# First modulation gate from split float32r products, and stage semaphores reused

### Which function is being tuned?

```python
m = silu(mod) @ w_ada + b_ada                     # w_ada: 256 x 2304, float32
sh_msa, sc_msa, g_msa, sh_mca, sc_mca, g_mca, sh_mlp, sc_mlp, g_mlp = split(m, 9)
x = x + window_attention(ln(x) * (1 + sc_msa) + sh_msa) * g_msa
x = x + topk_cross_attention(ln(x) * (1 + sc_mca) + sh_mca, context) * g_mca   # top 16 of 1601 scores
x = x + swiglu(ln(x) * (1 + sc_mlp) + sh_mlp) * g_mlp
# the second block: self attention, cross attention and a GELU layer, with two gates of its own
```

### What was edited?

The gate of the window attention (gate 0) is computed otherwise. VectorE splits its 256 columns of `w_ada` and `silu_bc` into a high part of 12 bits and the rest, typed float32r, with nine operations. TensorE multiplies high by high, high by low and low by high, each as two products of 64 rows, one on each half of the array, into two banks, and VectorE adds both. The splits stand in VectorE's program between `silu_bc` and the copies of the context banks. Their scratch space is `v_sb`, whose memset on GpSimd now waits for them. Besides this the semaphores of each attention are given back after it, and the SyncE program of the output projection that follows sets them to zero ahead of its prefetch, so the next attention uses the same numbers.

```diff
+SPLIT = 2.0 ** 12 + 1.0
...
+        def stage_sem(name):
+            used.append(stage.enter_context(nc.semaphore(name)))
+            return used[-1]
...
-                    nc.gpsimd.memset(v_sb[:, :, :, :], 1.0)
...
+                    pool.wait_ge(split_ok, 3)
+                    nc.gpsimd.memset(v_sb[:, :, :, :], 1.0)
...
+                    pe.wait_ge(split_ok, 3)
+                    pe.wait_ge(ctx_ok[0], 4)
+                    pe.wait_ge(ctx_ok[1], 4)
+                    pairs = [(k, a, b) for k in range(CB) for a, b in ((silu_hi, gate_hi), (silu_hi, gate_lo), (silu_lo, gate_hi))]
+                    for g in range(1):
+                        for n, (k, a, b) in enumerate(pairs):
+                            for half in range(2):
+                                quad = slice(half * P // 2, (half + 1) * P // 2)
+                                nc.tensor.matmul(ps[:, 2 + g // 2 + 2 * half, (g % 2) * C:(g % 2) * C + C], a[quad, k, :], b[quad, k, g, :],
+                                                 start=(n == 0), stop=(n == len(pairs) - 1), tile_position=(half * P // 2, 0))
                     for g, (wn, _, i) in enumerate(GATES):
+                        if g < 1:
+                            continue
...
+                    dve.wait_ge(s_ok, 1)
+                    dve.wait_ge(ada_in, 32)
+                    for k in range(CB):
+                        nc.vector.scalar_tensor_tensor(gate_u[:, k, :, :], gate_w[:, k, :, :], SPLIT, gate_w[:, k, :, :], ALU.mult,
+                                                       ALU.subtract).then_inc(split_1, 1)
+                    nc.vector.scalar_tensor_tensor(silu_u, silu_bc[:, :, :], SPLIT, silu_bc[:, :, :], ALU.mult, ALU.subtract
+                                                   ).then_inc(split_1, 1)
+                    for k in range(CB):
+                        dve.wait_ge(split_1, k + 1)
+                        nc.vector.scalar_tensor_tensor(gate_hi[:, k, :, :], gate_w[:, k, :, :], SPLIT, gate_u[:, k, :, :], ALU.mult,
+                                                       ALU.subtract).then_inc(split_1, 1)
+                    dve.wait_ge(split_1, 3)
+                    nc.vector.scalar_tensor_tensor(silu_hi, silu_bc[:, :, :], SPLIT, silu_u, ALU.mult, ALU.subtract).then_inc(split_1, 1)
+                    for k in range(CB):
+                        dve.wait_ge(split_1, k + 4)
+                        nc.vector.tensor_tensor(gate_lo[:, k, :, :], gate_w[:, k, :, :], gate_hi[:, k, :, :].bitcast(F32), ALU.subtract
+                                                ).then_inc(split_ok, 1)
+                    dve.wait_ge(split_1, 6)
+                    nc.vector.tensor_tensor(silu_lo, silu_bc[:, :, :], silu_hi.bitcast(F32), ALU.subtract).then_inc(split_ok, 1)
                     for g in range(4):
...
-                        nc.vector.tensor_tensor(gates[:, g, :], src, gate_rows[:, g, :], ALU.add)
+                        nc.vector.tensor_tensor(gates[:, g, :], src, gate_rows[:, g, :], ALU.add).then_inc(split_1, 1)
+                    for g in range(1):
+                        dve.wait_ge(split_1, 7 + g)
+                        nc.vector.tensor_tensor(gates[:, g, :], ps[:, 4 + g // 2, (g % 2) * C:(g % 2) * C + C], gates[:, g, :], ALU.add)
...
-             o_ps, o_read, o_step) = (sem(f"{pfx}_{n}") for n in (
+             o_ps, o_read, o_step) = (stage_sem(f"{pfx}_{n}") for n in (
...
                 def _(sp):
+                    for number in used:
+                        sp.sem_clear(number)
+                    used.clear()
                     prefetch(sp)
...
         window_attention("win")
+        stage.close()
         out_project(0, w_o, "so", 0, nothing)
...
```

More of the change, by code:

```diff
@@ L20 @@
 BF16 = mybir.dt.bfloat16
+F32R = mybir.dt.float32r
 U8 = mybir.dt.uint8
@@ L103, in sem @@
             return ctx.enter_context(nc.semaphore(name))
+        stage = ExitStack()
+        used = []
+        def stage_sem(name):
+            used.append(stage.enter_context(nc.semaphore(name)))
+            return used[-1]
         x_res = sb("x_res", [P, NT, C])
@@ L135, in build @@
         mask_u8 = sb("mask_u8", [1, CTX], U8)
+        gate_parts = sb("gate_parts", [P, 2, CB, 1, C], F32R)
+        silu_parts = sb("silu_parts", [P, 2, CB, P], F32R)
         ln_stats = sb("ln_stats", [P, NT, 6])
@@ L198, in setup @@
             rows = tok[0:N_COLUMNS, 15, 0:P]
+            mask_put = sem("set_mask_put")
+            gate_w = w_ada0.rearrange("p k (i c) -> p k i c", c=C)[:, :, 2:3, :]
+            gate_hi, gate_lo = (gate_parts[:, i, :, :, :] for i in range(2))
+            silu_hi, silu_lo = (silu_parts[:, i, :, :] for i in range(2))
+            gate_u = v_sb[:, :, :, :].rearrange("p t h d -> p (t h d)")[:, 0:CB * C].rearrange("p (k g n) -> p k g n", k=CB, g=1)
+            silu_u = v_sb[:, :, :, :].rearrange("p t h d -> p (t h d)")[:, 1536:1536 + CB * P].rearrange("p (k n) -> p k n", k=CB)
+            split_ok, split_1 = sem("set_split"), sem("set_split_1")
             gate_rows = work[:, 0:len(GATES) * C].rearrange("p (g n) -> p g n", g=len(GATES))
@@ L204, in setup @@
             ctx_ok = [sem("set_ctx_ok0"), sem("set_ctx_ok1")]
-            mask_put = sem("set_mask_put")
             w_in = sem("set_w")
@@ L697, in attention @@
             (loaded0, loaded1, v_ready, a_ready, a_read, m_step, parts_ok, mT_ok, mT_out, mrow_in, st_ok, p_ok, pv_ok, acc_out, o_ps, o_read,
-             o_step) = (sem(f"{pfx}_{n}") for n in (
+             o_step) = (stage_sem(f"{pfx}_{n}") for n in (
                  "loaded0", "loaded1", "v_ready", "a_ready", "a_read", "m_step", "parts", "mT", "mT_out", "mrow_in", "st", "p", "pv",
@@ L702, in attention @@
             if mask:
-                mask_in = sem(f"{pfx}_mask_in")
+                mask_in = stage_sem(f"{pfx}_mask_in")
             def steps(eng, emit):
@@ L983, in topk_attention @@
             (loaded0, loaded1, v_ready, a_ready, scanned, copied, t_step, m_step, parts_ok, mT_ok, mT_out, mrow_in, thr_ok, marks_d,
-             marks_a, st_ok, p_ok, pv_ok, acc_out, o_ps, o_read, inverse, o_step, counted, kept) = (sem(f"{pfx}_{n}") for n in (
+             marks_a, st_ok, p_ok, pv_ok, acc_out, o_ps, o_read, inverse, o_step, counted, kept) = (stage_sem(f"{pfx}_{n}") for n in (
                  "loaded0", "loaded1", "v_ready", "a_ready", "scanned", "copied", "t_step", "m_step", "parts", "mT", "mT_out",
@@ L1449, in redo_selection @@
             (loaded, v_ready, a_ready, a_read, t_step, marked, marks_ok, m_step, parts_ok, mT_ok, mT_out, mrow_in, st_ok, p_ok,
-             pv_ok, acc_out, o_ps, o_read, o_step, unit_done) = (sem(f"redo_{n}") for n in (
+             pv_ok, acc_out, o_ps, o_read, o_step, unit_done) = (stage_sem(f"redo_{n}") for n in (
                  "loaded", "v_ready", "a_ready", "a_read", "t_step", "marked", "marks_ok", "m_step", "parts", "mT", "mT_out",
```

### What does the profiler show before the change?

One profiled execution on the slowest core, in us unless ns is written; L12 is line 12 of the kernel. 1 busy time (PEld: TensorE's weight loads), 2 busy tenths in 40 slices (PEclk: granted clock), 3 DMA queues, 4 the chain that ended last, 5 costly groups with the idle time before them and its releaser, 6 DMA issues. The chain is left out here.

```text
span 3968.7 us, 68667 instructions
## 1 busy us (share of the span) xinstructions
PE 3316.3 (84%) x18773; PEld 1431.3 (36%) x18774; DVE 2865.7 (72%) x9799; ACT 2387.0 (60%) x3844; POOL 122.5 (3%) x244
## 2 busy tenths in 40 slices
PE   6667588888888888838968999999985999999979
PEld 5445233333333333315542322222333233333346
DVE  3436899999998999834257888787865777777731
ACT  1232688778787888811125777777762666666641
POOL 0001000000000000001000000000010000000011
PEclk6757798889888999968977999999997999999989
DMA  4422100000000000000041000000003000000000
GB/s 137 158 80 73 56 11 13 9 9 15 10 9 9 9 16 9 1 10 26 1 156 38 17 9 16 16 16 16 16 1 121 15 22 14 14 14 14 15 1 22
DMA packets 85313, 120.83 MB, mean 30 GB/s; under 512 B 13120, under 2 KB 70570, under 8 KB 84493
## 3 DMA queue, kind: packets, MB, share of 16 engines
q1 hardware_dynamic: 79853, 111.65, 9.1%
q10 hardware_dynamic: 5152, 5.71, 0.5%
HBM read 67.11 MB, written 49.69 MB: 29 GB/s over the span
## 5 line engine op out<-in xcount | busy, mean ns | idle before, releaser
L919 DVE TENSOR_REDUCE part_max<-ps 128x1 f32<-128x1024 f32 (+1 forms) x1024 | 1086.4, 1102 | 218.7 <-PE ps L788 210.3
L887 ACT ACTIVATE work<-ps 128x512 f32<-128x512 f32 (+1 forms) x1856 | 1046.7, 595 | 320.4 <-PE ps L804 274.2
L804 PE MATMUL ps<-q_stack,k_stack 99*128 99x512 bf16 (+1 forms) x1856 | 663.3, 389 | 45.7 <-ACT work L887 30.9
L788 PE MATMUL ps<-k_stack,q_stack 97*128 97x512 bf16 (+1 forms) x2048 | 561.5, 367 | 50.2 <-DMA k_stack<-k_rows 42.9
L1208 ACT ACTIVATE work<-ps 128x512 f32<-128x512 f32 (+1 forms) x832 | 465.3, 600 | 195.9 <-PE ps L1106 195.1
L817 PE MATMUL ps<-work,v_head 128*32 128x512 f32 (+1 forms) x3712 | 537.8, 610 | 0.0
L1103 PE MATMUL ps<-q_stack,k_stack 99*128 99x512 bf16 (+1 forms) x832 | 348.4, 419 | 127.9 <-ACT work L1208 119.3
L1268 DVE MAX8 cand<-scratch 128x8 f32<-128x80 f32 (+1 forms) x2560 | 416.8, 228 | 45.8 <-ACT scratch L1192 35.3
L1268 DVE MAX8 cand<-hT 128x8 f32<-128x80 f32 (+1 forms) x2560 | 421.3, 227 | 22.6 <-ACT hT L1192 22.6
L804 PEld LDWEIGHTS ps<-q_stack,k_stack 99*128 99x128 bf16 (+1 forms) x1856 | 154.6, 97 | 698.9 <-ACT work L887 599.0
L1082 PE MATMUL ps<-k_stack,q_stack 97*128 97x512 bf16 (+1 forms) x1024 | 234.4, 355 | 138.5 <-ACT scratch L1192 62.3
(11 more groups left out here) (212 smaller groups left out, 3292.4 us busy)
## 6 DMA issues: line engine op xcount, KB each, us to landing
q_stack<-q_rows SPq DMA_DIRECT2D x64, 384.0 KB, 3.6
q_rows<-work SPq DMA_DIRECT2D x32, 384.0 KB, 2.5
k_stack<-k_rows SPq DMA_DIRECT2D x32, 384.0 KB, 4.4
k_rows<-work SPq DMA_DIRECT2D x28, 384.0 KB, 2.5
k_stack<-k_rows SPq DMA_DIRECT2D x33, 300.2 KB, 4.0
q_rows<-work SPq DMA_DIRECT2D x32, 256.0 KB, 2.9
k_rows<-work SPq DMA_DIRECT2D x28, 256.0 KB, 2.9
q_stack<-max_T SPq DMA_DIRECT2D x386, 1.0 KB
```

What stands on the lines that cost most here:

```text
L788: last = nc.tensor.matmul(ps[:, bank + (k0 - lo) // 512, 0:w], q_stack[0:A_ROWS, e, q:q + P], k_stack[0:A_ROWS, e, k0:k0 + w], start=True, ...
L804: nc.tensor.matmul(out, k_stack[0:B_ROWS, e, u * P:u * P + w], q_stack[0:B_ROWS, e, c * QC:(c + 1) * QC], start=True, stop=True).then_inc( ...
L887: act.activation(probs[0:w, slot_of(e, c, u), :], ps[0:w, bank_of(e, c, u), :], ACT.Exp).then_inc(p_ok, 1)
L919: nc.vector.reduce_max(part_max[:, c % 2, a:a + 1], s, axis=AX.X).then_inc(a_read, 1)
```

### How fast was the old version?

| | |
|---|---|
| Runs | 3965.09, 3966.62, 3977.03 us |
| Profiled execution: its own time | 3970.18 us |
| Its span in the trace | 3968.7 us |
| Granted TensorE clock, mean | 0.896 of full speed |
| Busy | PE 84%, VectorE (DVE) 72%, ScalarE (ACT) 60%, GpSimd (POOL) 3% |
| Setup: context transposes restart, modulation products, gate products, first layer norm starts | 27.7, 29.7, 55.3, 63.8 us |
| Second modulation weight (`w_ada1`): issued at, time to landing | 5.63 us, 16.1 us |
| Granted clock from 29.6 to 55.2 us, from 55.2 to 61.5 us | 0.50, 0.72 |

### What was expected?

Only the setup's own chain, in the first 64 us of a 3969 us span, was taken to count. Splits 3.5, last addition 0.4 and gate products 0.6 made 4.5 us slower: likeliest 3971 us, range 3963 to 3979.

### Did it help?

Run time went down by 1.5%.

The kernel after took 3910.91 us (median of 4 runs, 3901.37 to 3914.49), the timed kernel before 3969.33 us in its 4 runs. The ratio is 0.9847, with a 95% interval of 0.9823 to 0.9871: 1.5% faster, 58 us, where 4.5 us slower had been forecast.

A forecast was written before the change was run, and what follows sets the result against it.

The forecast's parts named there:

- Nine splits on the path that releases PE: Setup, between silu_bc and VectorE's context bank copy: nine 256-column operations at 0.35 to 0.4 us add about 3.5 us.
- Gate products: Setup, first gate on PE: twelve single-pass half-array products replace four float32 instructions of 1.25 us, adding 0 to 1.2 us.
- Last addition: Setup, VectorE after the gate products: the addition of the second half, behind a wait, adds 0.4 us.
- The memset of `v_sb` and the zeroing of semaphores: On GpSimd and SyncE, both idle in their stages: the late memset and the semaphore clears cost nothing.
- The repeated unit: Repeated selection: new gate rounding could unflag the one unit, worth at least 54 us, giving about 3915 us; chance 3%.

### Why was the prediction wrong?

The forecast was 3971 us, 4.5 us above the kernel before, within 3963 to 3979; the kernel after took 3910.9 us. The main cause of the measured 58 us is a unit of the top-k attention that the timed build of the kernel before (the program that gave the times before) selected again and the kernel after did not. The stage took 87.8 us with it and 23.8 us without, 64 us apart. With one unit flagged by hand, a new build of the kernel before took 3966.4 us, level with the timed one (ratio 0.9991, 0.9976 to 1.0006). The runs leave the change no part in this. The kernel before, built anew without any edit, had no repeated unit either and took 3905.6 us, and against that build the change makes no difference that can be measured (medians of nine runs each: 3909.6 us after, 3908.4 us before).

Point by point:

- *Nine splits on the path that releases PE, 3.5 us.* Right in kind and 0.4 us too high. PE restarted 3.12 us later (30.85 against 27.73 us). The float32 operations of 256 columns took 0.42 us each and followed each other every 0.34 us. The Trainium skill, "VectorE: DVE Perf Modes", section on the TRN2 errata, gives (N + 151) / 0.96 ns for a float32 addition of two tensors, checked there at 512 and 2048 columns; an estimate by it is 424 ns at 256 columns. The subtractions of two tensors in the trace took 418 ns, which agrees.
- *Gate products, 0 to 1.2 us longer: the new ones 1.2 us with the halves of the array overlapping, the float32 gate that they replace 1.25 us.* The sum was in the range, 1.16 us longer, but by luck, as both sizes were too low. The twelve half-array products took 1.57 us (58.47 to 60.04 us). The 1.25 us was a fifth of all five gates, an average over both levels of the clock; the four float32 instructions of the first gate began at the low level and took 1.85 us (55.27 to 57.12 us). So the new gate was 0.28 us shorter. The sixteen float32 instructions behind it took 5.84 us in place of 4.40 us, because the clock rose later in this execution. That is not the change's alone: in seven kernels with the setup of before, the twenty instructions took from 6.2 to 7.5 us.
- *Last addition, 0.4 us.* Right, 0.41 us; it moved the operation behind it by 0.34 us. The terms measured 3.12 + 1.16 + 0.34 = 4.62 us, and the setup ended 4.69 us later. Over the traces that is a middle value: the first layer norm started at 68.48 and 67.69 us in the two builds of the kernel after, and between 63.43 and 65.28 us in the six kernels whose setup is that of before.
- *The memset of `v_sb` and the zeroing of semaphores cost nothing.* No run shows a cost. With the semaphore part alone the kernel took 3905.6 us, as the plain text of before built anew did.
- *The repeated unit, named as the strongest way to the other side, 3915 us without it, at 3%.* Its price was near: at least 54 us were forecast for the unit and 64 us measured, and the kernel after took 3911 us. The chance of it was the step that failed. It was argued from how exact the new gate is, as if only the arithmetic of the change could move a flag. The runs show that the flag was not fixed by the text of the kernel: with gate 0 in float32 the unit stayed away (3917.8 us), with only the semaphores changed too (3905.6 us), and with nothing changed as well (3905.6 us). The work under a data-dependent branch in the timed kernel before should have been taken as a property of that build, which another may lack.

Which unit it was can be read from the trace: ahead of the repeated selection the engines loaded nine head flags and then four unit flags of that head, which is head 8 and its fourth unit, number 35 (counted from 0, four units a head). With unit 38 forced they loaded ten and three. By the reference's formulas the closest 16th and 17th score lie in unit 38, so a tie there was not what flagged the timed build, and the run in which unit 38 could not be flagged by its count could say nothing of it. That a tie of two scores is behind it at all was argued and not shown.

Open: what in the timed build of the kernel before, or in the values that it worked on, flags unit 35, and by which of the tests. It is not the list of instructions, which is the same in both builds, and it does not vary from run to run. Whether the two builds had the same inputs and the same places and content in memory, no run shows.

### What carries over to other kernels?

Where a kernel branches on its data, count the passes of the branch in both traces before explaining a difference: here one pass more was worth 64 us, fourteen times the 4.7 us by which the setup ended later. The loads of the flags ahead of the branch say which pass it was. If unlike edits all give the same gain, build the unedited text anew next; that one run settled what four edits had not. A few operations put ahead of a copy that another engine waits for cost their full time, here 3.1 us, however idle their engine is over the stage. A term read as an average over two levels of the clock fits neither: 1.25 us stood for a gate that took 1.85 us.

### What did the runs show of the hardware?

The rise of the clock is seen in the weight loads of the float32 products. Below are the rows of `silu_bc`'s products in the kernel before by line, for 55.2 to 58.6 us and for 58.6 to 61.6 us (count, busy us, mean ns):

```profile
L299 PEld LDWEIGHTS ps<-scratch,silu_bc 128*128 128x128 f32 x9 | 2.9, 336 | 0.6
...
L299 PEld LDWEIGHTS ps<-scratch,silu_bc 128*128 128x128 f32 x12 | 2.4, 202 | 0.4
```

And in the kernel after, for 60.04 to 64.5 us and for 64.5 to 66 us:

```profile
L329 PEld LDWEIGHTS ps<-scratch,silu_bc 128*128 128x128 f32 x12 | 3.7, 320 | 1.1 <-issue 0.2
...
L329 PEld LDWEIGHTS ps<-scratch,silu_bc 128*128 128x128 f32 x5 | 1.0, 190 | 0.1
```

A load takes about 336 ns at the low level (1.2 GHz; the granted clock is 0.50 in the kernel before from 29.6 to 58 us) and 190 ns at the high one (2.4 GHz). The float32 instructions follow each other every 427 ns at the low level and every 216 ns at the high one. PE had worked without a gap since 27.73 us before and since 30.85 us after, and the loads became short at 58.8 and at 64.4 us. The 3 us of late start do not settle when the rise comes. In two kernels with the setup of before PE restarted at 27.41 and 27.48 us, and the clock rose at 58.4 and 61.0 us. In the second build of the kernel after PE restarted at 31.22 us, the clock rose at 62.3 us, and the sixteen instructions took 4.67 us in place of 5.83 us:

```profile
60.42 4.67 PE L329 MATMUL ps<-scratch,silu_bc 128*128 128x256 f32 x16
...
65.12 0.19 DVE L383 TENSOR_TENSOR mod<-ps,cols 128x30 f32<-128x30 f32 x1 [31.56 <-PE ps L329]
```

One view misleads here. The windows of the kernel after give a granted clock of 1.00 over all of this stretch:

```profile
58.40:60.04 1.64, 1.64 (x13) 1.40 (x13) 0.00 (x0) 0.00 (x0) 0.00 (x0) 1.00 0.00 0
60.04:65.90 5.86, 5.84 (x18) 4.48 (x16) 0.00 (x0) 0.00 (x0) 0.00 (x0) 1.00 0.00 0
```

(Columns: window, its length, busy time and count of PE, PEld, DVE, ACT and POOL, granted clock, DMA share, GB/s.) The loads of 320 ns on average contradict it, and the duration of one instruction is the better witness. The trace of the kernel after has no record of the clock ahead of 64.4 us.

Of the twelve float32r products ten lasted 412 ns each, the first two 576 and 579 ns. They began in pairs, one for each half of the array: the two of a pair 3 to 7 ns apart, and the pairs 213 ns apart behind the first. So the halves worked side by side, at the low clock. The Trainium skill, "TensorE: Matmul & The Clock Gate", section on packing small matmuls, says that tiles of the array on different rows work at the same time; the 3 to 7 ns between the two of a pair agree, though no run here did the same products one half at a time.
